# Transformer decoder layer: the rounding of an expert's second weights on ScalarE, their residual on VectorE

**Profiler page.** The page is one execution under the profiler, slowest core; times in us unless marked ns, Lnnn a source line. Parts: engine busy times, 40 slices in busy tenths (PEclk is TensorE's granted clock), DMA queues, the critical chain, the costliest instruction groups (busy, mean ns, idle before and its releaser), DMA issues.

```text
span 742.4 us, 11629 instructions
## 1 busy us (share of the span) xinstructions
PE 615.9 (83%) x3499; PEld 528.2 (71%) x3499; DVE 537.8 (72%) x1069; ACT 427.2 (58%) x1210; POOL 212.3 (29%) x193
## 2 busy tenths in 40 slices
PE   4779999887898878999999999986878598898840
PEld 4677878676895767888888888875658376676720
DVE  4856867767757567787878777777565389999934
ACT  4438878757764264766666666764521356666500
POOL 0220200334104931050505040114124433344455
PEclk9869999968999999999999999996798799999985
DMA  8898452555358465364646464552756422222136
GB/s 266 246 309 218 127 142 83 140 152 105 66 146 191 89 188 137 102 178 128 161 121 173 107 153 124 137 125 92 311 209 232 143 63 96 88 94 89 61 113 190
DMA packets 49982, 109.41 MB, mean 147 GB/s; under 512 B 15042, under 2 KB 18114, under 8 KB 48778
## 3 DMA queue, kind: packets, MB, share of 16 engines
q1 hardware_dynamic: 41402, 86.83, 41.9%
q0 software_dynamic: 5504, 16.69, 7.7%
q10 hardware_dynamic: 3024, 5.25, 1.9%
HBM read 71.65 MB, written 37.09 MB: 146 GB/s over the span
## 4 chain that ended last, share of the span: by engine, by line
PE 59%; DVE 16%; ACT 9%; issue 8%; DMA 5%; POOL 4%; POOLq 0%; SPq 0%; DVEq 0%; ACTq 0%
PE bank L1383 25%; PE scores L1383 17%; PE bank L1500 6%; PE bank L1469 5%; ACT probs L871 5%; DVE probs L1128 4%; DVE rowmax L1109 3%; POOL rows_by_expert L778 2%; DVE probsT_lo L1119 2%; POOL gath L800 2%; DMA pk<-qk_scratch_lo 1%; ACT oT L882 1%; PE scores L1623 1%; PE scores L1456 1%; DMA gath<-results_by_expert,slot_u 1%
## 5 line engine op out<-in xcount | busy, mean ns | idle before, releaser
L871 ACT ACTIVATE probs<-scores,negmax 100x100 f32<-100x100 f32 (+1 forms) x256 | 112.4, 455 | 20.3 <-DVE negmax L1112 18.4
L1128 DVE TENSOR_SCALAR probs<-probs,rowrec 100x100 f32<-100x100 f32 (+1 forms) x256 | 89.8, 414 | 2.3
L1119 DVE TENSOR_TENSOR probsT_lo<-bank,probsT_hi 128x400 fp32r<-128x400 f32 (+1 forms) x128 | 70.6, 570 | 27.8 <-ACT probsT_hi L861 27.2
L1469 PE MATMUL bank<-ident,probs 100*128 100x100 f32 (+2 forms) x512 | 65.2, 261 | 22.3 <-DVE probs L1128 17.8
L1469 PEld LDWEIGHTS bank<-ident,probs 100*128 100x128 f32 (+2 forms) x512 | 55.3, 151 | 32.1 <-DVE probs L1128 24.1
L861 ACT ACTIVATE probsT_hi<-bank 128x400 fp32r<-128x400 f32 (+1 forms) x128 | 61.2, 501 | 25.8 <-PE bank L1469 24.8
L1109 DVE TENSOR_REDUCE rowmax<-scores 100x4 f32<-100x400 f32 (+1 forms) x64 | 71.0, 1110 | 2.4 <-PE scores L1446 2.4
L1383 PE MATMUL bank<-cx,xwk 128*128 128x362 f32 x360 | 68.6, 340 | 2.6 <-issue 2.6
L1383 PE MATMUL bank<-xwv,cx 128*128 128x512 f32 (+1 forms) x264 | 66.6, 401 | 1.4 <-POOL cx L752 1.4
L1383 PEld LDWEIGHTS bank<-cx,xwk 128*128 128x128 f32 x360 | 60.9, 194 | 5.2 <-issue 4.9
L882 ACT ACTIVATE oT<-bank,xbv 32x100 f32<-32x100 f32 x128 | 42.9, 335 | 33.6 <-PE bank L1500 32.4
(11 more groups left out here) (282 smaller groups left out, 1670.3 us busy)
## 6 DMA issues: line engine op xcount, KB each, us to landing
kp<-k_scratch_hi SPq DMA_DIRECT2D x32, 362.0 KB, 5.0
raw<-in_w SPq DMA_DIRECT2D x8, 1024.0 KB, 10.2
stage<-in_ctx POOLq DMA_DIRECT2D x16, 362.0 KB, 4.1
k_scratch_hi<-knat SPq DMA_DIRECT2D x16, 362.0 KB, 2.4
k_scratch_lo<-knat SPq DMA_DIRECT2D x16, 362.0 KB, 3.1
kp<-k_scratch_lo SPq DMA_DIRECT2D x16, 362.0 KB, 6.4
rows_by_expert<-zeros SPq DMA_DIRECT2D x4, 1280.0 KB, 10.1
xg<-rows_by_expert SPq DMA_DIRECT2D x20, 256.0 KB, 2.6
```

The costliest lines, as they stand in the source:

```text
L871: last = nc.scalar.activation(P[:, j, probs_col(n):probs_col(n) + src.shape[-1]], src, ACT.Exp, bias=nb[:, j:j + 1], scale=SCALE, accum_ou ...
L1119: nc.vector.tensor_tensor(PT[1][0:kc, c, :], bank[4 + ci % 2][0:kc, 0:4 * T], PT[0][0:kc, c, :], ALU.subtract).then_inc(pt_lo, 1)
L1128: last = nc.vector.tensor_scalar(P[:, j, c0:c0 + width], P[:, j, c0:c0 + width], rr[:, j:j + 1], None, ALU.mult)
L1469: last = nc.tensor.transpose(bank[4 + ci % 2][0:kc, T * j:T * (j + 1)], P[:, j, probs_col(n) + 128 * c:probs_col(n) + 128 * c + kc], ident ...
```

**Starting point.**

| what | value |
|---|---|
| median of three runs | 749.0 us |
| span of the profiled execution | 742.4 us |
| the chain reaches the loop's first load of rows | 588.31 us |
| loop in steady state, Silu of tile 3 to Silu of tile 19 | 613.94 to 705.98 us |
| in 613.9 to 706 us (92.10 us): busy VectorE | 89.77 us |
| busy TensorE (matmul) | 81.97 us |
| busy ScalarE | 58.39 us |
| busy GpSimd | 39.44 us |
| granted TensorE clock there | 1.00 |

**Computes.**

```python
def _L0_ffn_ref(x, gate_w, gate_b, W1, W2, W3, Ws1, Ws2, Ws3):
    logits = xt @ gate_w.T
    scores = jax.nn.softmax(logits.astype(jnp.float32), axis=-1)
    _, idx = jax.lax.top_k(scores + gate_b, TOPK)
    weights = jnp.take_along_axis(scores, idx, axis=1).astype(x.dtype)
    dw = jnp.zeros((T, E), x.dtype).at[jnp.arange(T)[:, None], idx].add(weights)
    h = jax.nn.silu(jnp.einsum('td,eid->tei', xt, W1)) * jnp.einsum('td,eid->tei', xt, W3)
    y = jnp.einsum('tei,edi,te->td', h, W2, dw)
    z = jax.nn.silu(xt @ Ws1.T) * (xt @ Ws3.T) @ Ws2.T
    return (y + z).reshape(B, S, D)

x = x + _L0_attn_ref(_layernorm(x), ...)
x = x + _L0_xattn_ref(_layernorm(x), ctx_2048, ...)
x = x + _L0_ffn_ref(_layernorm(x), ...)
```

**Modification.** In the loop `w2` is rounded by ScalarE (an activation Copy behind the copy of the result of tile j-2, ahead of the Silu of tile j) rather than by VectorE, and its residual is made by VectorE, in the place where the rounding stood, rather than by GpSimd. GpSimd has no work in the loop. The wait of VectorE for the second product of tile j-2 falls away; ScalarE had that wait already, ahead of the same place.

```diff
--- before.py
+++ after.py
@@ -779,16 +779,6 @@
                         out=xs_d, out_offset=bass.IndirectOffsetOnAxis(ap=slot_u[:, c, b:b + 1], axis=0),
                         in_=xn3[:, b, :], in_offset=None).then_inc(scattered, 16)
 
-            def w2_low(j, i):
-                e = expert(pool, j)
-                pool.wait_ge(w2_hi, j + 1)
-                pool.wait_ge(raw2_in, 16 * NE)
-                nc.gpsimd.tensor_tensor(w2[i][1][:, :, :], raw2_of(e), w2[i][0][:, :, :], ALU.subtract).then_inc(w2_lo, 1)
-            pool.wait_ge(tmap_ok, 1)
-            with pool.Fori(0, NT // 2) as i:
-                for par in range(2):
-                    w2_low(2 * i + par, par)
-
             for i in range(2):
                 pool.wait_ge(y_stored[i], 16 * (NT // 2))
             pool.wait_ge(down_mm, NT)
@@ -978,6 +968,12 @@
             w13_high(1, 1, 0)
             rows_high(0)
 
+            def w2_high(j, i):
+
+                e = expert(act, j)
+                act.wait_ge(raw2_in, 16 * NE)
+                nc.scalar.activation(w2[i][0][:, :, :], raw2_of(e), ACT.Copy).then_inc(w2_hi, 1)
+
             def y_high(j, i, stores=None):
 
                 act.wait_ge(down_mm, j + 1)
@@ -1004,6 +1000,7 @@
                         h_high(j - 1)
                     if done + par >= 2:
                         y_high(j - 2, par, i - 1 if done + par >= 4 else None)
+                    w2_high(j, par)
                     act.wait_ge(up_mm, j + 1)
                     if done + par >= 2:
                         act.wait_ge(h_ok, j - 1)
@@ -1317,8 +1314,9 @@
                     nc.vector.tensor_tensor(w13[i][1][:, k, :], raw13_of(e)[:, k, :], w13[i][0][:, k, :],
                                             ALU.subtract).then_inc(w13_lo, 1)
 
-            def w2_high(i, e):
-                nc.vector.tensor_scalar(w2[i][0][:, :, :], raw2_of(e), 1.0, None, ALU.mult).then_inc(w2_hi, 1)
+            def w2_low(j, i, e):
+                dve.wait_ge(w2_hi, j + 1)
+                nc.vector.tensor_tensor(w2[i][1][:, :, :], raw2_of(e), w2[i][0][:, :, :], ALU.subtract).then_inc(w2_lo, 1)
 
             def rows_low(j):
                 dve.wait_ge(xt_hi, j + 1)
@@ -1347,10 +1345,7 @@
                         w13_low(j + 1, 1 - par)
                     if done + par >= 1:
                         h_low(j - 1)
-                    e = expert(dve, j)
-                    if done + par >= 2:
-                        dve.wait_ge(down_mm, j - 1)
-                    w2_high(par, e)
+                    w2_low(j, par, expert(dve, j))
                     dve.wait_ge(silu_ok, j + 1)
                     if done + par >= 2:
                         dve.wait_ge(ht_mm, j - 1)
```

**Effect.** Change in run time: +0.69%.

The changed kernel is slightly slower: the ratio of its runs to those of the kernel before is 1.0069, with a 95% interval of 1.0047 to 1.0090. The medians of 20 runs each are 749.13 us (746.71 to 754.54) and 744.8 us (741.03 to 750.58). On 744.8 us the ratio is 5.1 us, the interval 3.5 to 6.7 us. The profiled execution took 754.24 us with a span of 752.5 us, 5 us above the median; the loop is therefore compared by itself.

The account below looks back on a forecast made before the run. The prediction took the bound to move from VectorE to ScalarE at 5.7 us a tile; some 16 steady tiles gaining 0.05 to 0.1 us each, plus the edges, save 1.5 to 2 of 749 us: 747.3 us, range 741 to 752.5.

Parts of the forecast that it names:

- VectorE was the bound, and GpSimd held it up: Expert loop before the change: VectorE has no gap and loses some 1.6 us a tile of 5.75 to GpSimd's subtract.
- the bound would pass to ScalarE's side at nearly the old period: Expert loop: VectorE falls to 4.5 us a tile, ScalarE bounds at 5.7 against 5.75 before.
- ScalarE's own cycle: ScalarE per tile: 4.50 us of work, 1.03 for the copy, 0.15 for the read, 5.7 us in all.
- The stretch from Silu to the end of the DMA issue: ScalarE in each tile: runs almost without a pause for 4.50 us, with 1.34 us of slack up to the next Silu.
- the read of the expert's number behind the DMA issue: ScalarE ahead of w2's copy: adds 0.1 to 0.2 us a tile that nothing hides.
- The prediction's rival: Read behind the DMA issue costs 0.6 us, ScalarE's cycle 6.1, kernel 756 us; chance of over 1% slower 0.07.
- that the order of the loop gives no longer ring: From w2's copy, VectorE's 1.1 + 0.4 + 0.7 and TensorE's 2.9 until the next Silu: 5.1 us, below ScalarE's 5.7.
- The edges: Ends of the expert loop: the last tile, without w13 copies on ScalarE, gains about 0.6 us; the first tiles lose about 0.3.

**Why the prediction was wrong.**

The prediction was 747.3 us against 749.0, a small gain within 1%; what came was a loss of 0.69%, clear of the measurement's spread. Its main steps, one by one:

**Right: VectorE was the bound, and GpSimd held it up.** The prediction read a 2.80 us `w13` subtract that ended 1.08 us after GpSimd's. With GpSimd out of the loop a pair of these subtracts took 2.35 us rather than 3.9. With both parts of `w2` on VectorE and GpSimd idle, a tile took 5.60 us although VectorE had more to do. The Trainium skill, SBUF — State Buffer, "Who interferes with whom", says that a VectorE instruction with two SBUF inputs contends with a GpSimd instruction that reads SBUF, and that the ports they share are an exclusive lock, where the order of issue decides who blocks. The trace agrees: 2.80 us for the subtract that met GpSimd's, 1.2 us for one alone.

**Right: the bound would pass to ScalarE's side at nearly the old period; and ScalarE's own cycle was forecast at 5.7 us.** With `w2` copied by ScalarE and the residual out of the way, at the end of VectorE's step or left on GpSimd, a tile took 5.69 us. Yet the sum was right by luck, by two errors that cancel. The stretch from Silu to the end of the DMA issue was read as 4.50 us of work; it is 4.03 (650.36 to 654.39 us with the residual moved), since the 4.50 held a wait for the rows' transposes and a read exposed by it: from Silu to the `w13` copies it was 1.17 us before and is 0.75 with the residual moved. And the read of the expert's number behind the DMA issue was put at 0.15 us; it is 0.68 to 0.76. The prediction's rival, a read of 0.6 us and so a cycle of 6.1, had the read nearly right and the total wrong, as it kept the 4.50. The Trainium skill, DMA: Bandwidth & Descriptors, "Latency and other measured facts", has some 600 ns as a floor for a `tensor_load`. The trace differs and decides here: the load itself takes 0.29 us on the queue, and 0.68 us pass from the end of the DMA issue to the start of the copy, with the register operations in them.

**Wrong, and decisive: that the order of the loop gives no longer ring** (a ring is a chain of waits that comes back to where it began)**.** The prediction added up, from the end of `w2`'s copy, 1.1 us of residual, 0.4 and 0.7 us on VectorE and 2.9 on TensorE until the next Silu, found 5.1 us and held that against ScalarE's 5.7. That path does not close within one tile. The residual of `w2` stands ahead of h_tile and of the rows' residual in VectorE's order, and cannot start before ScalarE has rounded `w2`, which ScalarE does last, just ahead of Silu. So the path goes from one copy of `w2` over the residual, h_tile (the gated h), the residual of the next tile's rows, the product of the next tile and the transposes behind it to ScalarE's rows, 7.02 us (648.20 to 655.22), and then over ScalarE's own `w13` copies, h, result, DMA issue and read to the next copy but one, 4.80 us (660.02). That is 11.82 us for two tiles, 5.9 a tile, above ScalarE's own 5.69. The prediction's path also ended at Silu, while the rows now wait for the transposes, which uncovers the read ahead of `w13`: 0.71 us from rows to `w13`, where it was 0.52 in the tile ahead and 0.48 with the residual moved.

**The main cause of the measured loss is this place of the residual, ahead of h_tile.** With that one line moved behind the rows' residual the ratio to the kernel before fell from 1.0069 to 0.9979 (0.9946 to 1.0012) and a tile from 5.90 to 5.69 us. That ratio is the one that was forecast for the change as it stands, 747.3 to 749.0 or 0.9977. With the residual made twice in its place the ratio rose to 1.0319 (three of its 20 tiles ran at a lower granted clock, 0.79 rather than 1.00), and a tile at a clock of 1.00 to 6.71 us, though VectorE idled 0.65 us just ahead of it. There a second path bound the loop, one that closes within one tile: from the copy of `w2` over both residuals, h_tile, the transposes of h and ScalarE's rounding of h to the next copy, 6.76 us in one tile and 6.67 in the next. Idle time on an engine is no room for work that stands in a ring. With the read of the expert's number moved early and the residual left in its place, the 0.7 us gap ahead of the copy of `w2` closed and the time stayed (1.0068): in one tile of two Silu then waited 0.41 us for TensorE, in the other the early read held up a `w13` copy by 0.52 us, and the path over two tiles was again 7.03 and 4.80 us.

**The edges.** The prediction let the last tile gain 0.6 us and the first tiles lose 0.3. From the Silu of tile 0 to that of tile 4 the loop lost 1.1 us, and from the Silu of tile 18 to the last store 0.25. With the residual moved, the first tiles still lost 0.7 us, and the end gained 0.7 (10.32 us for 10.99), so in the end the forecast gain came once the residual stood last.

**What stays open.** The loop is 3.4 us longer by the traces, the runs say 5.1 us with an interval from 3.5. The rest was not located: it would lie in parts that the change leaves alone, where traces of kernels with the same work differ by more (the first Silu comes at 596.0 to 602.8 us in the eight traces).

The change becomes a gain when two things are added to it: with the residual last and the read early the kernel took 0.9938 (0.9915 to 0.9962) of the time before, 5.50 us a tile.

**What to carry to other kernels.**

When work moves to another engine, write down for each new wait what stands behind it in the program's order on the waiting engine, and follow that path until it comes back to where it began, over two tiles if the buffers allow two; compare that with the engines' own sums per tile, and do so for every such path, for when one grows another can become the bound. A residual that is needed late should not stand ahead of work that is needed now, however idle the engine looks. In this kernel a read of a register was exposed where it stood behind a DMA issue (0.68 us) or behind a wait that was reached late; two reads were hidden in the tiles where a `w13` copy of 1.06 us was at work ahead of them and the wait had been met early.

**What the runs showed of the hardware.**

- The read of a register from SBUF on ScalarE's queue took a load of 0.29 us and register operations of 0.15, and from the end of a DMA issue to the start of the next activation 0.68 to 0.76 us passed. With the read done ahead it was 0.14 us. The reads go one by one: two of them, with the branch of the loop ahead of them and behind a late rows' wait, let the second `w13` copy idle 0.52 us even though a copy of 1.06 us ran meanwhile. Two of the forms of instruction that a read is made of, for the whole changed kernel (ns: shortest, median, longest):

```profile
...
L564 ACTq FUSED_REGOPS  x81: 42/152/170, 582.2 to 712.0; - x81
L564 ACTq TENSOR_LOAD <-tmapi x60: 273/280/879, 581.6 to 711.7; - x60
...
```

- A 128x1024 subtract took GpSimd 2.4 us and VectorE 1.2, and while GpSimd's ran, a VectorE subtract that began 0.7 us later took 2.80 us and ended 1.08 us after GpSimd's, as if it had begun only then.
